# A decoder layer: the stage ahead of the first scores in 27 slots, context matmuls in visits of 3, 3, 3 and 4 key tiles

**Profiler page.** The page is one execution under the profiler, slowest core; times in us unless marked ns, Lnnn a source line. Parts: engine busy times, 40 slices in busy tenths (PEclk is TensorE's granted clock), DMA queues, the critical chain, the costliest instruction groups (busy, mean ns, idle before and its releaser), DMA issues. The chain is left out here.

```text
span 1697.5 us, 23880 instructions
## 1 busy us (share of the span) xinstructions
PE 1601.3 (94%) x7915; PEld 978.5 (58%) x7930; DVE 962.2 (57%) x1847; ACT 888.2 (52%) x1994; POOL 1099.1 (65%) x1003
## 2 busy tenths in 40 slices
PE   5988999999999999999999999999999999999984
PEld 3555655556665666556565666556665666565542
DVE  5214565655567565755567565755567565766632
ACT  2552456454655465554655465554655456544552
POOL 2120696668666886668666886668656886677662
PEclk8997999999999999999999999999999999999996
DMA  7320000000000000000000000000010000000000
GB/s 176 89 60 1 0 8 18 13 7 1 8 23 14 7 8 23 7 14 1 7 24 14 7 8 23 7 13 1 7 24 13 7 7 8 7 14 7 8 14 13
DMA packets 59477, 30.15 MB, mean 18 GB/s; under 512 B 39644, under 2 KB 55004, under 8 KB 59356
## 3 DMA queue, kind: packets, MB, share of 16 engines
q1 hardware_dynamic: 59356, 28.63, 6.5%
HBM read 26.12 MB, written 2.23 MB: 17 GB/s over the span
## 5 line engine op out<-in xcount | busy, mean ns | idle before, releaser
L1080 DVE TENSOR_REDUCE pmax<-p_mx 128x1 f32<-128x402 f32 x1024 | 547.0, 571 | 316.6 <-PE p_mx L1361 304.9
L639 POOL TENSOR_TENSOR acc<-acc,probs 128x512 f32<-128x512 f32 x512 | 640.7, 1280 | 91.5 <-ACT probs L873 90.3
L873 ACT ACTIVATE probs<-p_sc 128x512 f32<-128x512 f32 (+1 forms) x832 | 469.3, 598 | 407.2 <-PE p_sc L1379 405.4
L1388 PE MATMUL p_pv<-probs,kv 128*64 128x512 f32 (+1 forms) x1664 | 406.2, 606 | 0.0
L1378 PE MATMUL p_sc<-Q,K 128*128 128x512 f32 (+1 forms) x832 | 371.8, 447 | 3.7 <-ACT probs L873 2.4
L1361 PE MATMUL p_mx<-K,Q 128*128 128x402 f32 x1024 | 334.4, 371 | 6.1 <-ACT sums L713 2.4
L1379 PE MATMUL p_sc<-Q,K 128*128 128x512 f32 (+1 forms) x832 | 328.6, 395 | 0.0
L1361 PEld LDWEIGHTS p_mx<-K,Q 128*128 128x128 f32 x1024 | 182.1, 190 | 173.3 <-issue 117.3
L608 POOL TENSOR_TENSOR ps<-ps,s_inv 128x512 f32<-128x512 f32 x96 | 119.9, 1248 | 131.9 <-DVE s_inv L989 131.5
L1388 PEld LDWEIGHTS p_pv<-probs,kv 128*64 128x64 f32 (+1 forms) x1664 | 99.5, 136 | 182.9 <-issue 131.0
L1378 PEld LDWEIGHTS p_sc<-Q,K 128*128 128x128 f32 (+1 forms) x832 | 153.7, 185 | 74.2 <-ACT probs L873 23.2
(11 more groups left out here) (204 smaller groups left out, 1696.6 us busy)
## 6 DMA issues: line engine op xcount, KB each, us to landing
sums<-r_dram SPq DMA_DIRECT2D x64, 128.0 KB, 2.9
kv_in<-in_ctx_dram SPq DMA_DIRECT2D x8, 384.0 KB
x_in<-in_x_dram SPq DMA_DIRECT2D x8, 256.0 KB, 3.6
out_dram<-xn SPq DMA_DIRECT2D x8, 256.0 KB, 2.2
qm<-in_L_ffn_w_gate_dram SPq DMA_DIRECT2D x2, 512.0 KB, 4.6
probs<-in_L_xattn_Wq_dram SPq DMA_DIRECT2D x8, 128.0 KB, 2.2
probs<-in_L_xattn_Wo_dram SPq DMA_DIRECT2D x8, 128.0 KB, 2.4
ctxT<-in_L_xattn_Wq_dram SPq DMA_DIRECT2D x8, 128.0 KB, 2.2
```

What stands on the lines that cost most here:

```text
L639: pool.tensor_tensor(a[:, cs], a[:, cs], probs[:, slot(b, q, t), cs], ALU.add).then_inc(add_pool[s], 1)
L873: act.activation(probs[0:m, slot(b, q, t), s * QC:(s + 1) * QC], p_sc[0:m, s, :], ACT.Exp).then_inc(p_ready[s], 1)
L1080: dve.tensor_reduce(pmax[q % 2][:, c // 4, c % 4:c % 4 + 1], m_bank("mx", b, q, c)[:, 0:CH], AX.X, ALU.max).then_inc(m_out[M_BANK["mx", b, ...
L1388: ins = pe.matmul(p_pv[s * DC:(s + 1) * DC, :], kv[bp][0:m, t, 0:DC], probs[0:m, slot(b, q, t), s * QC:(s + 1) * QC], start=t == 0, stop=t ...
```

**Timings so far.**

| what | value |
|---|---|
| median of 3 runs | 1698.43 us |
| profiled execution, its own time | 1699.2 us |
| its span | 1697.5 us |
| TensorE busy | 1601.3 us (94%) |
| VectorE busy | 962.2 us (57%) |
| ScalarE busy | 888.2 us (52%) |
| GpSimd busy | 1099.1 us (65%) |
| mean granted TensorE clock | 0.976 |
| granted clock, 30 to 40 us and 40 to 50 us | 0.67 and 0.50 |
| TensorE busy, 200 to 600 us | 390.74 of 400 us |
| first score chunk of the first stage starts | 154.97 us |

**Computes.**

```python
x = x + attn(layernorm(x))            # 16 heads of 16, causal
h = layernorm(x)                      # cross-attention, 16 heads
q_hk  = (h @ Wq.T).reshape(b, s, 16, 128)
q_big = einsum('bshk,hkq->bshq', q_hk, w_kc_q)
q_r   = einsum('bshq,hqr->bhsr', q_big, W_qr)
k_r   = einsum('bld,hdr->bhlr', kv_rope, W_kr)
attn  = softmax(einsum('bhsr,bhlr->bhsl', q_r, k_r))     # 1601 keys
ctx_c = einsum('bhsl,bld->bhsd', attn, kv_rope)
x = x + einsum('bhsd,hkd->bshk', ctx_c, w_kc_kv).reshape(b, s, 2048) @ Wo.T
x = x + bitlinear(sigmoid(bitlinear(x, w_gate)) * bitlinear(x, w_up), w_down)
# bitlinear: w -> clip(round(w / scale), -1, 1) * scale, scale = mean(|w|) + 1e-5
```

**Modification.** In each group of heads the context matmuls move from visits of 2 tiles (at steps 0, 2, 3, 5, 7, 9 and 11, the first two for the group before) to visits of 4, 3, 3 and 3 tiles (steps 1, 4, 7 and 10, the first for the group before). The 32 chunks are spread again over the steps, with two behind a visit and one elsewhere. The first stage goes from 34 to 27 slots: self-attention of batch 0 starts in slot 1, one fold starts every three slots (stage 1 first, then 0 and 2, then 3) from three sets of buffers instead of two, VectorE copies stage 1 of folds 0 to 5 out of PSUM, GpSimd quantises the feed-forward weights in place of VectorE, keys are transposed ahead of the output projection, and the 32 chunks run in slots 22 to 26 beside the last folds. The order of the loads changes with it: x first, the feed-forward weights behind the first fold's.

```diff
-PV_AT = {0: ((-1, 10), (-1, 11)), 2: ((-1, 12),), 3: ((0, 0), (0, 1)), 5: ((0, 2), (0, 3)), 7: ((0, 4), (0, 5)), 9: ((0, 6), (0, 7)), 11: ((0, 8), (0, 9))}
+PV_AT = {1: ((-1, 9), (-1, 10), (-1, 11), (-1, 12)), 4: ((0, 0), (0, 1), (0, 2)), 7: ((0, 3), (0, 4), (0, 5)), 10: ((0, 6), (0, 7), (0, 8))}
 SUM_AT = 2
-CHUNK_PLAN = {1: (0, 0, 2), 2: (1, 1, 2), 3: (1, 1, 2), 4: (1, 1, 1), 5: (1, 1, 2), 6: (1, 1, 0), 7: (1, 1, 2), 8: (1, 1, 1), 9: (1, 1, 2), 10: (1, 1, 0)}
+CHUNK_PLAN = {1: (0, 0, 2), 2: (1, 1, 1), 3: (1, 1, 1), 4: (1, 1, 2), 5: (1, 1, 1), 6: (1, 1, 1), 7: (1, 1, 2), 8: (1, 1, 1), 9: (1, 1, 1), 10: (1, 1, 2)}
...
+FIRST_PE = {1: ["x1T"], 2: ["kq"], 3: ["v"]}
...
+for _n in range(GROUPS + 2):
...
+    if _n >= 2:
+        FIRST_PE[4 + _n].append(f"t{_n - 2}")
...
+    if _n < GROUPS:
+        FIRST_PE[4 + _n].append(f"s{_n}")
...
+FIRST_PE[16] += ["k0"]
+FIRST_PE[17] += ["k1"]
+FIRST_PE |= {18: ["pv3", "k2"], 19: ["op", "k3"], 20: ["x2T"]}
+SLOTS = 27
+FOLD_SETS = 3
+for _n in range(NH // 2):
+    for _after, _stages in ((1, (1,)), (3, (0, 2)), (5, (3,))):
+        for _stage in _stages:
+            FOLD_AT.setdefault(3 * _n + _after, []).append((_n, _stage))
+FOLD_DVE = 6
+FIRST_QUERIES = 21
+FIRST_CHUNKS = {22 + n: range(7 * n, min(7 * n + 7, NPC)) for n in range(5)}
...
+A_FIRST_POOL = ["lna", "mask", "n0", "n1", "n2", "f00", "n3", "f01", "n4", "rope0", "n5", "rope1", "n6", "rope2", "n7", "f10", "n8", "f11", "rope3", *(f"n{_n}" for _n in range(9, GROUPS)), "f20", "f21", "lnb"]
...
             for s in range(SLOTS):
-                if s < FOLD_STAGES * (NH // 2):
-                    fold(*divmod(s, FOLD_STAGES))
+                for name in FIRST_PE.get(s, ()):
+                    a_side(0, 0, name)
+                if s == FIRST_QUERIES:
+                    pe.wait_ge(fold_mne, 2)
+                    pe.wait_ge(ffw_te, 12)
+                    query_proj(0, 0, 0)
+                if s in FIRST_CHUNKS:
+                    pe.wait_ge(rows_set, 1)
+                    pe.wait_ge(fold_a2e, 14)
+                    for c in FIRST_CHUNKS[s]:
+                        chunk(0, 0, 0, c)
+                for hp, stage in FOLD_AT.get(s, ()):
+                    fold(hp, stage)
...
-            query_proj(0, 0, 0)
-            pe.wait_ge(rows_set, 1)
-            for c in range(NPC):
-                chunk(0, 0, 0, c)
-            max_rows(0, 0)
+            max_rows(0, 0)
+            pe.wait_ge(fold_mne, NH // 2)
...
-            for t in range(NK - 3, NK):
+            for _, t in PV_AT[1]:
                 context(NB - 1, 1, NQ - 1, t)
```

More of the change, by code:

```diff
@@ new lines @@
+FIRST_ACT = {0: ["x1"], 1: ["x1T"], 2: ["kq", "qm0", "qm1", "qm2", "qm3"], 3: ["v"], 4: ["e0"]}
+FIRST_DVE = {0: ["lna"], 4: ["m0"]}
+for _n in range(GROUPS + 2):
+    for _places in (FIRST_PE, FIRST_ACT, FIRST_DVE):
+        _places.setdefault(4 + _n, [])
+    if _n >= 5 and _n % 3 == 2:
+        FIRST_PE[4 + _n].append(f"pv{(_n - 5) // 3}")
+        FIRST_ACT[4 + _n].append(f"pv{(_n - 5) // 3}")
+    if _n >= 2:
+        FIRST_PE[4 + _n].append(f"t{_n - 2}")
+        FIRST_ACT[4 + _n].append(f"t{_n - 2}")
+    if _n < GROUPS:
+        FIRST_PE[4 + _n].append(f"s{_n}")
+        FIRST_ACT[4 + _n] += [f"e{_n}"] if _n else []
+        FIRST_DVE[4 + _n] += ([f"r{_n - 1}"] if _n else []) + ([f"m{_n}"] if _n else [])
@@ new lines @@
+FIRST_DVE[16] += ["r11", "k0"]
+FIRST_DVE[17] += ["k1"]
+FIRST_DVE |= {18: ["k2"], 19: ["op", "k3"]}
+FIRST_PE[16] += ["k0"]
+FIRST_ACT[16] += ["k0"]
+FIRST_PE[17] += ["k1"]
+FIRST_ACT[17] += ["k1"]
+FIRST_PE |= {18: ["pv3", "k2"], 19: ["op", "k3"], 20: ["x2T"]}
+FIRST_ACT |= {18: ["pv3", "k2"], 19: ["x2", "k3"], 20: ["x2T"]}
+SLOTS = 27
+FOLD_SETS = 3
+FOLD_AT = {}
+for _n in range(NH // 2):
+    for _after, _stages in ((1, (1,)), (3, (0, 2)), (5, (3,))):
+        for _stage in _stages:
+            FOLD_AT.setdefault(3 * _n + _after, []).append((_n, _stage))
@@ new lines @@
+FOLD_DVE = 6
+FIRST_QUERIES = 21
+FIRST_CHUNKS = {22 + n: range(7 * n, min(7 * n + 7, NPC)) for n in range(5)}
+FF_TOT_AT = {6: 0, 11: 1, 16: 2}
+FF_T_AT = {8: 0, 13: 1, 18: 2}
+FF_DVE_AT = {5: [(0, "sum")], 6: [(0, "scale")], 10: [(1, "sum")], 11: [(1, "scale")], 15: [(2, "sum")], 16: [(2, "scale")]}
+A_FIRST_PE = [name for s in range(SLOTS) for name in FIRST_PE.get(s, ())]
+A_FIRST_POOL = ["lna", "mask", "n0", "n1", "n2", "f00", "n3", "f01", "n4", "rope0", "n5", "rope1", "n6", "rope2", "n7", "f10", "n8", "f11", "rope3", *(f"n{_n}" for _n in range(9, GROUPS)), "f20", "f21", "lnb"]
@@ L178 @@
     SIDE_NTH[_kind, _b, _name] = _seen[_bank]
[L180 to L193, removed]
 ROPE_AT = {8: 0, 10: 1, 12: 2, 14: 3}
-FOLD_STAGES = 4
-FF_TOT_AT = {1: 0, 5: 1, 9: 2}
-FF_T_AT = {3: 0, 7: 1, 11: 2}
 LEAD = 2
@@ L316, in decoder @@
         f_room = ctxT[:, :, :].rearrange("p c s -> p (c s)")
[L317 to L328, removed]
+        f_set = [(probs[:, 0, :], probs[:, 1, 0:256], probs[:, 1, 256:768], probs[:, 1, 768:832], probs[0:R, 1, 832:960]),
+                 (probs[:, 2, :], probs[:, 3, 0:256], probs[:, 3, 256:768], probs[:, 3, 768:832], probs[0:R, 3, 832:960])]
@@ new lines, in decoder @@
+        f_x2, f_xn3 = (v[:, :, :].rearrange("p t d -> p (t d)") for v in (x2, xn3))
+        f_set.append((f_room[:, 0:1024], f_x2[:, 0:256], f_xn3, f_x2[:, 256:320], f_x2[0:R, 320:448]))
+        f_wq = [[w[:, 256 * a:256 * a + 256] for a in range(2)] for w, _, _, _, _ in f_set]
+        f_a2 = [w[0:R, 0:512] for w, _, _, _, _ in f_set]
+        f_kcq = [[w[:, 512 + 192 * a:704 + 192 * a] for a in range(2)] for w, _, _, _, _ in f_set]
+        f_kckv = [[(w[:, 896 + 64 * a:960 + 64 * a]) for a in range(2)] for w, _, _, _, _ in f_set]
@@ L329, in decoder @@
+        f_wqr = [[w[:, 128 * a:128 * a + 128].rearrange("p (t r) -> p t r", t=2) for a in range(2)] for _, w, _, _, _ in f_set]
+        f_wo = [[w[:, 256 * a:256 * a + 256].rearrange("p (t k) -> p t k", t=2) for a in range(2)] for _, _, w, _, _ in f_set]
+        f_woT = [w.rearrange("p (a n) -> p a n", a=2) for _, _, w, _, _ in f_set]
+        f_wkr = [w for _, _, _, w, _ in f_set]
+        f_wkrT = [w for _, _, _, _, w in f_set]
+        f_a1 = [x_in[1], x1[1]]
         small_w = {n: ps[i][:, :].rearrange("p (t n) -> p t n", t=2) for i, n in ((0, "wq"), (1, "wk"))}
@@ L331, in decoder @@
         small_wo = acc[1][:, :].rearrange("p (t h d) -> p t h d", t=2, h=NH)
-        ff_w = [hb[0], hb[1]]
+        ff_w = [probs[:, 4, :], probs[:, 5, :]]
+        ff_q = [f_room[:, 1024 + 512 * i:1536 + 512 * i].bitcast(BF16) for i in range(2)]
         x_loaded, kv_loaded, out_stored = sem("x_loaded", 16), sem("kv_loaded", 32), sem("out_stored", 16)
@@ L339, in decoder @@
         wt_full, wt_out = sem("wt_full"), sem("wt_out")
-        fold_loaded = [sem("fold_loaded0"), sem("fold_loaded1")]
+        fold_loaded = [sem(f"fold_loaded{i}") for i in range(3)]
         fold_t, fold_te = sem("fold_t"), sem("fold_te")
@@ L389, in d_at, with fold_bank @@
             return LEAD + SIDE_NTH.get(("d", b, name), 0)
+        def fold_bank(hp, a):
+            return (p_pv, p_mx[:, 2, :] if hp < NH // 2 - 1 else p_side[:, 1, :])[a]
         def m_bank(*use):
@@ L453, in fold_loads @@
             def fold_loads(hp):
-                fs = hp % 2
-                if hp >= 2:
-                    sp.wait_ge(fold_mn, hp - 1)
+                fs = hp % FOLD_SETS
+                if hp >= FOLD_SETS:
+                    sp.wait_ge(fold_mn, hp + 1 - FOLD_SETS)
                 for a in range(2):
@@ L479, in ff_loads @@
                     sp.dma_start(dst, srcs[2 * m + c]).then_inc(ffw_loaded, 16)
-            ff_loads(0)
             for s in counted:
                 sp.sem_inc(s, LEAD * PER[s.name])
+            load_x(0, 0)
             for name, w in (("wq", wq), ("wk", wk), ("wv", wv)):
@@ L490, in _ @@
             fold_loads(0)
+            ff_loads(0)
             for tab, src in ((cos_s, cos_t), (sin_s, sin_t)):
@@ L493, in _ @@
                 sp.dma_start(tab[0:LT, NK - 1, :], src[(NK - 1) * P:L, :]).then_inc(tab_loaded, 16)
-            load_x(0, 0)
             load_kv(0)
             fold_loads(1)
+            fold_loads(2)
             for m in range(1, 3):
+                fold_loads(m + 2)
                 ff_loads(m)
-                fold_loads(m + 1)
-            for hp in range(4, NH // 2):
+            for hp in range(5, NH // 2):
                 fold_loads(hp)
+            sp.wait_ge(fold_mn, NH // 2)
             load_x(1, 1)
@@ L688, in step, with ff_quantise @@
                     rope(b + 1, 1 - bp, ROPE_AT[n])
+            def ff_quantise(m, c):
+                k = 4 * m + 2 * c
+                pool.wait_ge(ffw_chain, 4 * m + 5)
+                if m and c == 0:
+                    pool.wait_ge(ffw_t, 4 * m)
+                pool.tensor_scalar(ff_w[c][:, :], ff_w[c][:, :], f_s[:, 9 + m:10 + m], MAGIC, ALU.mult, ALU.add).then_inc(ffw_sc, 1)
+                pool.wait_ge(ffw_sc, k + 1)
```

(131 more changed lines are left out.)

**Effect.** Faster: a run takes 0.59% less time than it did.

The changed kernel takes 1688.51 us (median of 14 runs, 1684.07 to 1697.18), the kernel before 1698.58 us (median of 13 runs): 0.9941 of it, 95% interval 0.9927 to 0.9956, or 10.1 us less. A fourteenth run of the kernel before was slow (2004.81 us) and is left out here; with it the median is 1698.93 us. The forecast was 1671 us, with 1650 to 1692 us as its range: the time lies inside the range, but the gain is 10 us where 27 us were forecast. The profiled execution took 1687.51 us with a span of 1685.5 us.

A forecast was written before the change was run, and what follows sets the result against it. TensorE, busy for 94% of the span, was taken to bound the kernel. 1698.4 us less 24 (first stage) and 4 (context visits), plus 1 (a fourth tile in the last visit), gave 1671 us, range 1650 to 1692 us.

The forecast's parts named there:

- the 24 us forecast there: First stage: about 10 us of hidden fold stages, 4 us from key transposes, perhaps 10 us from waits and half clock.
- Some four fold stages, about 10 us, are hidden beside the maxima: First stage: folds 6 and 7 fall largely beside VectorE's maxima, at 2.4 us of TensorE per stage of four pairs.
- nearly idle: First stage before the change: TensorE's state while VectorE runs the first maxima, over 15 us for 31 of them.
- Self-attention starts before the folds are through; the key transposes stand ahead (4 us); waits and the half clock of 30 to 49 us go (10 us): First stage: earlier self-attention, key transposes ahead of the projection give 4 us, waits and half clock perhaps 10 us.
- the 14 us forecast: First stage: the 4 us for key transposes and perhaps 10 us for waits and half clock, taken together.
- 14 us saved by fewer visits, 10 us given back, 4 us stay: Context visits: two entries of 0.22 us saved in each of 32 groups; new waiting of 0.3 us per group returns 10.
- the 10 us forecast: Groups of heads: key tiles 11, 12 and next 0 lack context matmuls behind their scores; 0.3 us new waiting per group.
- The price of a visit: Context visits: entering and leaving costs about 0.22 us, each tile 0.86 us; two tiles take 1.94 us, one 1.08 us.
- The other side: Groups of heads: TensorE waits 1.5 us per group for ScalarE, 48 us against 38 gained, ending at 1708 us; slower 0.07.

**Why the prediction was wrong.**

**The main cause of the outcome.** The change saves 10.1 us, nearly all of it in the first stage, and not the 24 us forecast there, because the folds that it moves beside VectorE's maxima are not hidden by them. Whole fold stages stand between bundles of seven chunks in TensorE's program. VectorE has at most three chunks in hand (three banks hold the chunks' scores until their maxima are taken, 0.49 us each), and a stage lasts 2.3 to 4.2 us, so VectorE runs dry: behind the first bundle it waited 8.2 us for chunks, and the last stage, behind the last chunk, held up the transpose of the finished maxima for 3.1 us more. With these folds left out the kernel took 1677.2 us against 1688.5 us, so they stood on the path with 11.3 us. With the same folds cut into pieces of one or two matmuls, seven of them ahead of the chunks and one behind each third chunk, it took 1680.0 us: 8.5 us of the 11.3 were a matter of order, about half of that by way of TensorE's clock (below).

**"Some four fold stages, about 10 us, are hidden beside the maxima": wrong, and the step that failed.** I took TensorE's idle time beside the maxima for room without asking in what portions it comes. The stretch from first chunk to first scores went from 19.7 to 33.0 us. With all folds ahead of the chunks the kernel took 1685.2 us, no more than with them among the chunks (the intervals overlap), and in the traces the first scores came 4.0 us earlier, at 161.5 us. So the overlap as built was worth nothing, or cost 4 us, where 10 us were forecast: that is about 14 of the 15 us that the first stage (9.2 us in the traces, not 24) fell short. Finer is not simply better: with a piece behind every chunk the kernel took 1686.5 us, as a lone chunk between pieces took 0.38 us and a piece 0.57 us of TensorE's time, and TensorE then set the pace. Nor was TensorE "nearly idle" beside the maxima of the kernel before. In this line of its view by windows (window, sum, busy time of TensorE, its weight loads, VectorE, ScalarE and GpSimd, granted clock, DMA share, GB/s) its matmuls, whose ends are modelled, fill the window at half the clock:

```profile
160.00:170.00 10.00, 10.00 (x22) 5.97 (x21) 10.00 (x22) 0.00 (x0) 0.00 (x0) 0.50 0.00 0
```

**"Self-attention starts before the folds are through; the key transposes stand ahead (4 us); waits and the half clock of 30 to 49 us go (10 us)": right in direction, and near in sum.** The first chunk came 22.5 us earlier, at 132.5 us, but 9.3 us of that only because four fold stages had moved behind it. The other 13.2 us, which the order with all folds ahead of the chunks kept up to its first scores, stand against the 14 us forecast; the two terms were not told apart. TensorE's granted clock from 30 to 50 us went from 0.67 and 0.50 to full, as the view by windows of the changed kernel shows:

```profile
30.00:40.00 10.00, 9.95 (x51) 5.62 (x49) 3.40 (x8) 6.06 (x22) 4.64 (x2) 1.00 0.51 138
40.00:50.00 10.00, 10.00 (x56) 6.08 (x57) 4.67 (x11) 6.21 (x24) 4.25 (x5) 1.00 0.40 109
...
120.00:130.00 10.00, 9.89 (x30) 5.61 (x29) 0.00 (x0) 1.86 (x6) 0.00 (x0) 0.65 0.00 0
130.00:140.00 10.00, 7.20 (x16) 3.43 (x17) 4.86 (x9) 2.19 (x6) 1.03 (x1) 0.70 0.00 1
```

But the clock fell later. It was 0.50 from 117 to 127 us, after TensorE had waited 2.9 us for the second layer norm and the last key tile, and rose again. It was 0.50 once more from 134 to 140 us, after a wait of 2.6 us for the queries and the first chunks at VectorE's pace, and from 155 to 164 us, behind chunks at VectorE's pace. So the fold stage of 135.5 us ran in pairs of 1.05 us instead of 0.58 us, and the one of 156.2 us as well: they took 4.2 us each, where the same two stages took 2.4 and 2.3 us with all folds ahead of the chunks. That is 3.7 us, about as much as the 4.0 us that the folds cost more among the chunks (13.3 us) than ahead of them (9.3 us). The half clock is thus a part of what the folds among the chunks cost. It is not the main one: the order with a piece behind every chunk ran at 0.99 from 140 to 150 us and gained only 2.0 us, which the noise covers.

In the order with a piece behind every third chunk the clock was 1.00 from 140 us on, and the second query projection (the last matmuls ahead of the first scores) took 1.96 us instead of 3.69 us. An estimate of the parts, from the two traces: from the start of the output projection to the first scores this order took 45.9 us (111.6 to 157.5 us), the changed kernel 56.5 us (109.0 to 165.5 us), so 10.6 us less. Of these 3.7 us are the two stages no longer at half clock and 1.7 us the query projection; the 5.2 us left are near what ten pieces of 0.57 us, hidden, are worth. No run separates the clock from the hiding.

**"14 us saved by fewer visits, 10 us given back, 4 us stay": nearly right in sum, incomplete in its reasons.** TensorE's busy time between the first and last scores fell by 16.2 us and its idle time rose by 13.8 us, so 2.4 us stayed in the traces; with the new visits and chunk plan alone, on the old first stage, the kernel took 1699.5 us against 1698.5 us, no gain, and with the new first stage alone 1688.4 us, the whole gain. The wait for ScalarE's exponentials rose by 7.9 us, near the 10 us forecast; at which key tiles it arises is not shown. What I had not seen are the waits for VectorE's maxima, 9.3 us for the chunks' banks and 7.3 us for the last maxima of a group, which were not there before, and the 10.3 us by which the side work's waits for ScalarE fell.

The price of a visit, 0.22 us beside 0.86 us per tile, held for visits of three and four tiles (2.80 and 3.66 us). The Trainium skill, TensorEngine Tiling (Array Packing), Key Properties, says that a change of the tiling mode drains TensorE; the context matmuls are the ones in half-width tiles (128*64) between full-width scores, and the trace's 0.22 us per visit agrees with a cost of that kind, though no run here isolates it.

**The other side** (1.5 us of new waiting per group, 1708 us) did not come: idle time rose by 13.8 us over 32 groups, 0.43 us per group.

**What to carry to other kernels.**

Idle time of an engine beside a slower one is room only in the portions in which the slower one has work in hand: here, with three banks of 0.49 us each, a piece of 0.57 us behind every third chunk was hidden, and a stage of 2.3 us or more behind every seventh was not. Before work is moved beside another engine's, compare the longest piece with what that engine has buffered, and count what each alternation costs. Saved work on a full engine in a chain of several engines is a gain only if the others keep up: 16.2 us of TensorE work less came out as 2.4 us in the traces and as no gain in the times, with the rest turned into waits.

**What the runs showed that was not expected.**

A single chunk between fold matmuls took 0.38 us of TensorE's time, start to start, where in the groups of heads a second chunk behind a first adds 0.18 us (two in a row last 0.53 us, one 0.35 us); so the alternation costs about 0.2 us, as much as the fixed part of a visit. And the granted clock of the stretch with the chunks depends on the order: 0.50 from 140 to 150 us with the folds left out and TensorE held to VectorE's pace (its matmuls, longer at that clock, still fill 9.22 of 10 us), 1.00 with a piece behind every third chunk and TensorE 9.95 of 10 us busy. With work in the gaps the clock was still up for the query projection behind them, 1.96 us against 3.68 us with the folds left out.
